# Expert products of a two-layer transformer: neighbouring matmuls write different PSUM banks

## The diff under test

Gate and up products of one block alternate, so that neighbouring matmuls go to a gate bank and to an up bank. Down products of two neighbouring row groups alternate as well, and the four pairs of row groups use six banks: the two of before, and the gate and up banks while these are free. The waits for free banks follow, and the places where the next tokens are turned (TURN_AT) and split (SPLIT_AT) move.

```diff
-    TURN_AT, SPLIT_AT = (1, 5), (2, 6)
+    TURN_AT, SPLIT_AT = (2, 6), (4, 7)
...
+        def eo_bank(q):
+            return (EO, (G_BANK[0], U_BANK[0]), EO, (G_BANK[1], U_BANK[1]))[q // 2][q % 2]
...
-                    for m, (free, ahead, bank, full) in enumerate(((sg_sb, A_SG, G_BANK, g_ps), (hid_sb, A_HID, U_BANK, u_ps))):
-                        pe.wait_ge(free, n - 1 + ahead)
-                        hi, lo = w_parts[v][m]
-                        terms = [(w, x, k) for w, x in ((hi, xg[v][0]), (lo, xg[v][0]), (hi, xg[v][1])) for k in range(KD)]
-                        for w, x, k in terms:
-                            last = nc.tensor.matmul(bank[f % 2][:, :], w[:, k * F0 + f * 128:k * F0 + (f + 1) * 128],
-                                                    x[:, k, h * SLOTS:(h + 1) * SLOTS],
+                    pe.wait_ge(sg_sb, n - 1 + A_SG)
+                    pe.wait_ge(hid_sb, n - 1 + A_HID)
+                    if f == 0 and h == 0 and not first:
+                        pe.wait_ge(y_sb, e * NQ - 4 + A_Y)
+                    if f == 1 and h == 0 and not first:
+                        pe.wait_ge(y_sb, e * NQ + A_Y)
+                    terms = [(w, x, k) for w, x in ((0, 0), (1, 0), (0, 1)) for k in range(KD)]
+                    for w, x, k in terms:
+                        for m, (bank, full) in enumerate(((G_BANK, g_ps), (U_BANK, u_ps))):
+                            last = nc.tensor.matmul(bank[f % 2][:, :], w_parts[v][m][w][:, k * F0 + f * 128:k * F0 + (f + 1) * 128],
+                                                    xg[v][x][:, k, h * SLOTS:(h + 1) * SLOTS],
                                                     start=(w, x, k) == terms[0], stop=(w, x, k) == terms[-1])
-                        last.then_inc(full, 1)
+                            if (w, x, k) == terms[-1]:
+                                last.then_inc(full, 1)
 
             def down(e, v, q):
-                h, p = q // 4, q % 4
-                if p == 0:
+                h = q // 4
+                if q % 4 == 0:
                     pe.wait_ge(hidden_sb, e * NF + (h + 1) * KF0)
-                pe.wait_ge(y_sb, e * NQ + q - 1 + A_Y)
+                if q == 2:
+                    pe.wait_ge(sg_sb, e * NF + NF - 1 + A_SG)
+                    pe.wait_ge(hid_sb, e * NF + NF - 1 + A_HID)
+                if q in (0, 4):
+                    pe.wait_ge(y_sb, e * NQ + q - 2 + A_Y)
                 hi, lo = w_parts[v][2]
                 terms = [(x, w, f) for x, w in ((hidden[0], hi), (hidden[1], hi), (hidden[0], lo)) for f in range(KF0)]
                 for x, w, f in terms:
-                    last = nc.tensor.matmul(EO[q % 2][:, 0:D], x[:, h * KF0 + f, p * 128:(p + 1) * 128],
-                                            w[:, f * D:(f + 1) * D],
-                                            start=(x, w, f) == terms[0], stop=(x, w, f) == terms[-1])
-                last.then_inc(eo_ps, 1)
+                    for u in (q, q + 1):
+                        last = nc.tensor.matmul(eo_bank(u)[:, 0:D], x[:, h * KF0 + f, u % 4 * 128:(u % 4 + 1) * 128],
+                                                w[:, f * D:(f + 1) * D],
+                                                start=(x, w, f) == terms[0], stop=(x, w, f) == terms[-1])
+                        if (x, w, f) == terms[-1]:
+                            last.then_inc(eo_ps, 1)
...
-                    for q in range(NQ):
+                    for q in range(0, NQ, 2):
                         if more and q in TURN_AT:
                             turn_over(e + 1, TURN_AT.index(q))
                         down(e, v, q)
...
-                        nc.scalar.activation(y[q][:, :], EO[q % 2][:, 0:D], ACT.Copy, scale=shares[:, bass.ds(e, 1), q:q + 1]
+                        nc.scalar.activation(y[q][:, :], eo_bank(q)[:, 0:D], ACT.Copy, scale=shares[:, bass.ds(e, 1), q:q + 1]
```

## The computation

```python
expert_weights, token_indices = jax.lax.top_k(expert_probs, cap)     # 16 experts, 64 slots for each of 16 groups
expert_inputs = jax.vmap(lambda h, i: h[i])(hidden_states, token_indices)
gate  = jax.nn.silu(jnp.einsum('becd,edf->becf', expert_inputs, w1))  # d = 256, f = 512
value = jnp.einsum('becd,edf->becf', expert_inputs, w2)
expert_out = jnp.einsum('becf,efd->becd', gate * value, w3)
weighted = expert_out * expert_weights[..., None]                     # scattered back and added
```

## Where the time went without the edit

| what | value |
|---|---|
| time, median of 3 runs | 1288.26 us (1288.01 to 1293.58) |
| profiled execution, span | 1287.0 us |
| TensorE (PE) matmul busy | 1215.7 us, 94% |
| VectorE, ScalarE, GpSimd busy | 712.7, 667.8, 689.7 us |
| gate and up matmuls (L1530), first to last start | 209.1 to 759.5 us, 1536 of them |
| down matmuls (L1543), first to last start | 234.4 to 771.2 us, 1536 of them |
| 270 to 310 us: PE, PE weight load, DVE, ACT, POOL busy | 40.00, 36.24, 21.14, 20.17, 24.25 us |
| granted TensorE clock in that stretch | 1.00 |

### Profiler output for the unedited kernel

One profiled execution on the slowest core, in us unless ns is written; L12 is line 12 of the kernel. 1 busy time (PEld: TensorE's weight loads), 2 busy tenths in 40 slices (PEclk: granted clock), 3 DMA queues, 4 the chain that ended last, 5 costly groups with the idle time before them and its releaser, 6 DMA issues. The chain is left out here.

```text
span 1287.0 us, 26024 instructions
## 1 busy us (share of the span) xinstructions
PE 1215.7 (94%) x9184; PEld 915.6 (71%) x9184; DVE 712.7 (55%) x1456; ACT 667.8 (52%) x1520; POOL 689.7 (54%) x690
## 2 busy tenths in 40 slices
PE   4999997999999999999999997999999999999976
PEld 2776655888888888888888885777655655555544
DVE  6787775444545444444444435777769534444434
ACT  2777754545555545544545545766732145555543
POOL 5555304565555556666565534333126747777750
PEclk9999998999999999999999999999999999999998
DMA  7234343444444445554444439400040059899968
GB/s 261 48 62 68 59 148 107 99 107 108 108 92 85 98 113 114 114 112 104 106 106 106 111 64 302 141 10 3 1 164 0 15 163 251 248 247 247 240 168 326
DMA packets 139028, 161.71 MB, mean 126 GB/s; under 512 B 79141, under 2 KB 104363, under 8 KB 137648
## 3 DMA queue, kind: packets, MB, share of 16 engines
q1 hardware_dynamic: 104656, 106.23, 27.8%
q0 software_dynamic: 32256, 52.46, 20.0%
q10 hardware_dynamic: 2016, 1.71, 0.4%
HBM read 122.60 MB, written 39.85 MB: 126 GB/s over the span
## 5 line engine op out<-in xcount | busy, mean ns | idle before, releaser
L1495 POOL DMA_INDIRECT x_dram<-e_y,rows x128 | 217.4, 1699 | 191.0 <-ACT e_y L1604 165.7
L1591 ACT CAST e_hidden_hi<-e_hid 128x512 fp32r<-128x512 f32 x128 | 79.4, 621 | 162.2 <-DVE e_hid L1639 162.2
L1530 PE MATMUL bank<-e_xg_hi,e_w_hi 128*128 128x512 f32 x512 | 159.2, 392 | 2.0 <-issue 2.0
L1433 POOL DMA_INDIRECT spare<-xn_dram,rows x128 | 124.9, 976 | 65.4 <-issue 38.4
L1639 DVE TENSOR_TENSOR e_hid<-e_sg,bank 128x512 f32<-128x512 f32 x128 | 88.1, 688 | 129.2 <-PE bank L1530 95.6
L1530 PE MATMUL bank<-e_xg_hi,e_w_lo 128*128 128x512 f32 x512 | 158.7, 391 | 0.0
L1530 PE MATMUL bank<-e_xg_lo,e_w_hi 128*128 128x512 f32 x512 | 158.7, 391 | 0.0
L1642 DVE TENSOR_TENSOR e_hidden_lo<-e_hid,e_hidden_hi 128x512 fp32r<-128x512 f32 x128 | 88.7, 693 | 87.8 <-ACT e_hidden_hi L1591 87.8
L1604 ACT ACTIVATE e_y<-bank,shares 128x256 f32<-128x256 f32 x128 | 60.7, 474 | 105.4 <-PE bank L1543 105.1
L2146 PE MATMUL bank<-wgu,e_xT 128*64 x320 | 111.7, 492 | 1.7 <-ACT w L2204 1.2
L2146 PE MATMUL bank<-w,e_xT 128*64 128x384 f32 x320 | 111.8, 493 | 0.0
(11 more groups left out here) (333 smaller groups left out, 2556.3 us busy)
## 6 DMA issues: line engine op xcount, KB each, us to landing
w<-in_L_ffn_w SPq DMA_DIRECT2D x48, 512.0 KB, 4.9
kT<-in_L_down SPq DMA_DIRECT2D x108, 192.0 KB
wgu<-in_L_gate_up SPq DMA_DIRECT2D x8, 1536.0 KB, 9.5
V<-in_L_down SPq DMA_DIRECT2D x52, 192.0 KB
kT<-ys_dram SPq DMA_DIRECT2D x4, 1024.0 KB, 10.1
xn_dram<-V SPq DMA_DIRECT2D x5, 512.0 KB, 12.0
X<-in_x SPq DMA_DIRECT2D x4, 512.0 KB, 10.1
b_cT<-in_ctx_p SPq DMA_DIRECT2D x4, 512.0 KB, 12.6
```

The source lines that it names most:

```text
L1433: nc.gpsimd.indirect_dma_start(out=xtok[q][:, :], out_offset=None, in_=xn_dram[:, :], in_offset=bass.IndirectOffsetOnAxis(ap=rows[:, e, q: ...
L1495: nc.gpsimd.indirect_dma_start(out=x_dram[:, :], out_offset=bass.IndirectOffsetOnAxis(ap=rows[:, e, q:q + 1], axis=0), in_=y[q][:, :], in_ ...
L1530: last = nc.tensor.matmul(bank[f % 2][:, :], w[:, k * F0 + f * 128:k * F0 + (f + 1) * 128], x[:, k, h * SLOTS:(h + 1) * SLOTS], start=(w, ...
L1591: nc.scalar.copy(hidden[0][:, f, :], hid[f % 2][:, :]).then_inc(hi_sb, 1)
```

## Forecast, written ahead of the run

The prediction took TensorE, with no idle time in the first layer's experts, as the bound. It added 1.5 us of waits for tokens and 1.7 us of scatters to 1288.3 us: 1291 us, between 1284 and 1297 us.

## Measured

New time over old: 1.0028, so close to no change.

| | before | changed |
|---|---|---|
| median of 20 runs each | 1289.49 us | 1293.60 us |
| ratio, 95% interval | | 1.0028 (1.0019 to 1.0036) |
| profiled execution, span | 1287.0 us | 1291.5 us |
| TensorE, first down product of expert 1 to that of expert 16 | 525.33 us | 525.98 us |

The changed kernel is a little slower: by the ratio about 3.6 us (0.0028 x 1289.5), where the two medians differ by 4.1 us and the two profiled executions by 4.5 us.

The account below looks back on a forecast made before the run.

Parts of the forecast that it names:

- The price of a product: First layer's experts on TensorE: every product carries 13 ns above its columns, not caused by the bank, and keeps it.
- Its rival: Same products: the bank causes the 13 ns, hidden by semaphore waits; 3072 products save 40 us, 1250 us; faster given 0.17.
- The second turning of tokens: In 15 experts TensorE waits for rows 2 and 3 evicted, cast and subtracted: 0 to 0.3 us each, 1.5 in sum.
- The end of the stage: After the last expert two scatters instead of one follow the last product, adding about 1.7 us.
- The first expert: First expert's split of the second half's tokens: the prediction named no added wait, only waits in 15 experts.
- The sum: Whole kernel: 1288.3 + 1.5 + 1.7, near 1291 us; within half a per cent 0.60, slower 0.23.

## Afterwards

### Why the prediction was right, and where its steps failed

The prediction was 1291 us, between 1284 and 1297 us, from two added terms of 1.5 and 1.7 us on 1288.3 us; the changed kernel took 1293.6 us against 1289.5 us for the kernel before over 20 runs, ratio 1.0028. The main cause is plain: what the change was to save does not exist here (a product of 512 columns takes 227 ns before and after), so only its small side costs are left, and the largest of them, 1.1 to 1.3 us, sits at the end of the stage.

- **The price of a product: right.** Each fp32r product takes 13 ns above its columns at 2.4 GHz (227 against 213 ns for 512). The prediction said that these are not the bank's, because the step into another bank was already no shorter. With the bank changing at every product, 512 columns still take 227 ns (12 products in 2.72 us) and 256 columns 120 ns (24 in 2.88 us). Its rival, that waits at the changes of bank had hidden a gain of 40 us, falls with that: inside a pair the bank changes without a wait. What the 13 ns are was not tried and stays open.
- **The second turning of tokens: the mechanism was right, the size at the low end.** It said that the turning waits for a chain of evictions, casts and subtractions, 2.8 us after the pair's end against 2.88 us of the next pair; the trace shows 2.81 us (309.54 to 312.35 us). It reckoned 0 to 0.3 us of waiting for each of 15 experts, 1.5 us in its sum. In the four profiles of kernels that run pairs there, the 15 experts took 0.65 to 0.73 us more than the 525.33 us before, 0.05 us each: the split ends 0.05 us ahead of the turning's first weight load, and what is lost is most of the head start of that load, 0.02 us now and 0.1 us before.
- **The end of the stage: about the right size, by a step that was wrong.** It said that two scatters instead of one would follow the last product, 1.7 us. But the scatters already ran behind the evictions in the kernel before: one every 1.86 us, results every 1.44 us. The queue is set by its first entry. In pairs, the last expert's first result is evicted later and the first scatter starts 3.70 us after its first down product, not 2.38 us; the fourth scatter starts later by as much, SyncE issues its loads once it has landed, and the barrier waits for SyncE. The scatters behind the fourth, which the prediction counted, do not hold back that barrier. With the last expert's products run one after the other the next stage started 13.46 us after them, not 14.63 us, and the ratio was 1.0010 (1.0000 to 1.0020); with one pair alone put into the kernel before it started 14.39 us after, not 13.32 us, ratio 1.0011 (0.9999 to 1.0022).
- **The first expert: missed, a term put at nothing.** There the second half's tokens are split between gate results. The gate's result now comes with the up result, 1.1 us later in its block, and TensorE waits for the split: 15.00 us instead of 14.51 us from that turning to the down products.
- **The sum: near, in part by luck.** The prediction added 3.2 us: the turning 0.8 us too much, the scatters 0.4 to 0.6 us too much, the first expert's 0.5 us missing. Its rounding is loose: its terms add up to 1291.5 us, 15 waits of 0.3 us are 4.5 and not 4 us, and its rival's 40 us would leave 1248 and not 1250 us. Its start of 1288.3 us came from 3 runs; 20 gave 1289.5 us. Measured were 3.6 us (ratio 1.0028, 2.4 to 4.6 us in its interval) and, in a second series of both kernels, 3.0 us (1.0023). The traces show 0.5 + 0.7 + 1.1 to 1.3 us, 2.3 to 2.5 us in all; the rest is not settled. In one of two profiles of the changed kernel the clock also fell to half behind the idle time and cost 1.7 us, but with that idle time filled by eight useless products the ratio was 1.0023 (1.0010 to 1.0035), no better than without. Nor does the mean granted clock of a whole run part the kernels: it was 0.985 over 35 runs of the kernel before and over 20 and 11 runs of the changed one. So a steady share of the clock is not shown.

### What to carry to other kernels

Before rearranging products for a suspected per-instruction cost, look for a place in the trace where the suspected condition already changes and see whether the step is shorter there. Running two results in turn makes both arrive at the end of the pair: look at who waits for the first of them, and above all at the last round, where no later work hides it. A serial queue behind a stage (here eight scatters, one every 1.86 us) is priced by when its first entry starts and by which entry the next stage waits for, here the fourth, not by what follows the last.

### What the runs showed of the hardware

The 13 ns that each fp32r product takes above its columns showed at the clock of 1.00 only. In the kernel before, the first expert's gate and up products begin at a clock of 0.50 (210.0 to 213.4 us):

```profile
210.08 1.05 PE L1530 MATMUL bank<-e_xg_hi,e_w_lo 128*128 128x512 f32 x2
210.93 1.06 PE L1530 MATMUL bank<-e_xg_lo,e_w_hi 128*128 128x512 f32 x2
...
213.49 1.05 PE L1530 MATMUL bank<-e_xg_lo,e_w_hi 128*128 128x512 f32 x2
```

Eight products take 213.49 - 210.08 = 3.41 us, 426 ns each, and 512 cycles at 1.2 GHz are 427 ns: nothing is left over.

Nor do the 13 ns go with every product at the full clock. In the next stage, each record of the fp32 value products (256 columns, several in a row into one bank, a new weight load for each) stands about 216 ns from the next at a clock of 1.00, as ScalarE's copies behind every eight of them show in the changed kernel's timeline:

```profile
780.61 0.59 ACT L1227 COPY V<-bank 128x512 f32<-128x512 f32 x1 [1.14 <-PE bank L1043]
782.34 0.59 ACT L1227 COPY V<-bank 128x512 f32<-128x512 f32 x1 [1.14 <-PE bank L1043]
```

1.73 us for eight records is 216 ns, some 3 ns above 512 cycles at 2.4 GHz; in the stretch with the clock at 0.53 such records stood 427 ns apart, 512 cycles at 1.2 GHz, so a record is read here as 512 cycles. The Trainium skill ("TensorE: Matmul & The Clock Gate", section "Wait — 56ns, not 53.3ns?") gives about 2.5 ns as the fixed cost of a matmul at the warm clock; the fp32 records, read so, agree with that, the fp32r products with 13 ns do not, and there the measurement decides.

The clock was not settled by the length of one idle time alone: in the changed kernel it read 0.53 in the stretch behind an idle time of 2.96 us and stayed at 1.00 behind one of 2.74 us, but in the kernel before it read 0.50 from 788.1 to 791.4 us, with an idle time of only 2.33 us there (786.1 to 788.4 us).
